# Storing split keys once and repeating their rows at the load

### What does this kernel compute?

```python
# B=4 batches, 512 queries, 1601 keys, 16 heads of width 16, model width 256
x = layernorm(x + banded_attention(x))
q = (x @ Wq.T).reshape(b, 512, 16, 16)
k = (ctx @ Wk.T).reshape(b, 1601, 16, 16)
v = (ctx @ Wv.T).reshape(b, 1601, 16, 16)
product = einsum('bqhd,bkhd->bhqk', q, k)
product = where(mask == 0, -1e20, product) / sqrt(16)
out = einsum('bhqk,bkhd->bqhd', softmax(product), v).reshape(b, 512, 256) @ Wo.T + bo
x = layernorm(x + out)
x = layernorm(x + mixture_of_experts(x))
```

### What was edited?

The DRAM buffer of the keys holds three rows (parts 0, 1, 2) per width index instead of six. A key piece is stored in one transfer of three rows instead of three transfers of three, two and one. A group's keys are loaded in three transfers, which read rows 0 to 2, rows 0 to 1 and row 0 into 48, 32 and 16 partitions. Queries are stored and loaded as before. The waits count accordingly: `stored` sums the transfers of a ring place.

```diff
-K_ROWS = [(0, 3, 0), (3, 2, 0), (5, 1, 0)]
+K_ROWS = [(0, 3), (3, 2), (5, 1)]
 Q_ROWS = [(0, 3, 0), (3, 2, 1), (5, 1, 2)]
...
+def stored(ring, before):
+
+    return sum(16 * (len(Q_ROWS) if PROJ[number % PIECES][0] else 1) for number in range(ring, before, SRING))
...
-    k_dram = nc.dram_tensor("k_dram", (B, ROWS, H, S2), BF16).ap()
+    k_dram = nc.dram_tensor("k_dram", (B, 3 * HD, H, S2), BF16).ap()
...
-                    act.wait_ge(s_store[number % SRING], 16 * 3 * (number // SRING))
+                    act.wait_ge(s_store[number % SRING], stored(number % SRING, number))
...
-            for row, count, part in (Q_ROWS if is_q else K_ROWS):
-                dst = (q_dram if is_q else k_dram)[z:z + 1].rearrange("a (i p) h n -> (a i) (p h) n", p=HD)
+            dst = (q_dram if is_q else k_dram)[z:z + 1].rearrange("a (i p) h n -> (a i) (p h) n", p=HD)
+            for row, count, part in (Q_ROWS if is_q else [(0, 3, 0)]):
...
-                sp.wait_ge(s_store[s], 16 * 3 * len(range(s, PIECES * (z + 1), SRING)))
+                sp.wait_ge(s_store[s], stored(s, PIECES * (z + 1)))
...
-            for dst, src in ((k_aug, k_dram), (q_aug, q_dram)):
-                sp.dma_start(dst[0:ROWS, slot, :, :],
-                             src[z:z + 1, :, g * GH:(g + 1) * GH, :].rearrange("a r h n -> (a r) h n")).then_inc(s_kl[slot], 16)
+            for row, count in K_ROWS:
+                sp.dma_start(k_aug[row * HD:(row + count) * HD, slot, :, :],
+                             k_dram[z:z + 1, 0:count * HD, g * GH:(g + 1) * GH, :].rearrange("a r h n -> (a r) h n")).then_inc(s_kl[slot], 16)
+            sp.dma_start(q_aug[0:ROWS, slot, :, :],
+                         q_dram[z:z + 1, :, g * GH:(g + 1) * GH, :].rearrange("a r h n -> (a r) h n")).then_inc(s_kl[slot], 16)
...
-                pe.wait_ge(s_kl[(group + 2) % SLOTS], 32 * (group // SLOTS + 1))
+                pe.wait_ge(s_kl[(group + 2) % SLOTS], 16 * (len(K_ROWS) + 1) * (group // SLOTS + 1))
```

More of the change, by code:

```diff
@@ L675, in act_step @@
                     for ring in range(SRING):
-                        act.wait_ge(s_store[ring], 16 * 3 * len(range(ring, PIECES * B, SRING)))
+                        act.wait_ge(s_store[ring], stored(ring, PIECES * B))
                 some = slice(rank_tiles(i)[0], rank_tiles(i)[-1] + 1)
```

### What did one profiled run look like?

One profiled execution on the slowest core, in us unless ns is written; L12 is line 12 of the kernel. 1 busy time (PEld: TensorE's weight loads), 2 busy tenths in 40 slices (PEclk: granted clock), 3 DMA queues, 4 the chain that ended last, 5 costly groups with the idle time before them and its releaser, 6 DMA issues. The chain is left out here.

```text
span 1462.6 us, 22666 instructions
## 1 busy us (share of the span) xinstructions
PE 1246.6 (85%) x6759; PEld 642.0 (44%) x6760; DVE 924.7 (63%) x3651; ACT 785.7 (54%) x1497; POOL 501.7 (34%) x434
## 2 busy tenths in 40 slices
PE   6348999989998999999999997698694799999956
PEld 3132343334333343433333242122363788888935
DVE  3319787776787776778777878981440445455538
ACT  2440566656666766656666654478241456656610
POOL 5513004130123130033130000067774477777731
PEclk9675899999999999999999998899897899999969
DMA  7895239667649767459523106047676987777468
GB/s 278 205 285 165 88 129 295 214 208 262 217 155 314 234 216 263 152 208 301 138 66 77 45 15 160 1 164 267 213 273 209 356 281 223 230 239 227 129 243 332
DMA packets 185033, 295.31 MB, mean 202 GB/s; under 512 B 22586, under 2 KB 164677, under 8 KB 182352
## 3 DMA queue, kind: packets, MB, share of 16 engines
q1 hardware_dynamic: 113344, 160.93, 36.6%
q10 hardware_dynamic: 54160, 90.91, 17.6%
q0 software_dynamic: 17408, 42.00, 7.8%
HBM read 139.72 MB, written 162.41 MB: 207 GB/s over the span
## 5 line engine op out<-in xcount | busy, mean ns | idle before, releaser
L1184 ACT ACTIVATE ground<-ps 128x512 f32<-128x512 f32 (+1 forms) x832 | 472.5, 602 | 280.8 <-PE ps L945 278.8
L898 PE MATMUL ps<-ground 96*128 96x401 bf16 (+1 forms) x1024 | 334.3, 354 | 45.8 <-DVE ground L907 33.8
L907 DVE CUSTOM_DVE_ANT_0 ps<-ps,spare 128x401 f32<-128x401 f32 (+1 forms) x512 | 280.0, 604 | 109.5 <-PE ps L898 107.8
L945 PE MATMUL ps<-ground 99*128 99x512 bf16 (+1 forms) x832 | 316.8, 391 | 36.3 <-ACT ground L1184 16.6
L907 DVE CUSTOM_DVE_ANT_0 ps<-ps,ground 128x401 f32<-128x401 f32 (+1 forms) x512 | 279.8, 604 | 89.3 <-PE ps L898 88.2
L898 PEld LDWEIGHTS ps<-ground 96*128 96x128 bf16 x1024 | 101.2, 99 | 331.4 <-DVE ground L907 233.7
L958 PE MATMUL ps<-ground 128*17 128x512 f32 (+1 forms) x1664 | 225.6, 615 | 0.9 <-ACT ground L1184 0.5
L1651 POOL DMA_INDIRECT y_dram<-qk,ground x192 | 190.2, 991 | 92.0 <-ACT qk L1625 47.7
L945 PEld LDWEIGHTS ps<-ground 99*128 99x128 bf16 (+1 forms) x832 | 81.9, 100 | 173.8 <-ACT ground L1184 111.1
L907 DVE DVE_READ_ACCUMULATOR2_ANT ground<- 128x1 f32 x1024 | 144.0, 141 | 0.0
L1625 ACT ACTIVATE qk<-ps,ground 128x256 f32<-128x256 f32 x192 | 82.2, 471 | 105.5 <-PE ps L1531 86.0
(11 more groups left out here) (241 smaller groups left out, 1433.7 us busy)
## 6 DMA issues: line engine op xcount, KB each, us to landing
xs_dram<-no_row ACTq DMA_DIRECT2D x24, 3072.0 KB, 11.7
arena<-xs_dram SPq DMA_DIRECT2D x192, 192.0 KB
ground<-k_dram SPq DMA_DIRECT2D x16, 1200.8 KB, 9.2
ground<-y_dram SPq DMA_DIRECT2D x8, 2048.0 KB, 23.2
ground<-in_mask ACTq DMA_DIRECT2D x16, 800.5 KB, 7.1
arena<-in_mask SPq DMA_DIRECT2D x12, 800.5 KB, 6.7
k_dram<-ground SPq DMA_DIRECT2D x24, 384.0 KB, 6.6
ground<-in_up_w SPq DMA_DIRECT2D x34, 256.0 KB, 6.1
```

Of the source, the lines that this page charges most:

```text
L898: nc.tensor.matmul(ps[:, n % MAX_BANKS, 0:w], q_aug[0:ROWS, (group + 2) % SLOTS, j, t * P:(t + 1) * P], k_aug[0:ROWS, (group + 2) % SLOTS, ...
L907: nc.vector.tensor_tensor_reduce(out=ps[:, n % MAX_BANKS, 0:w], in0=ps[:, n % MAX_BANKS, 0:w], in1=bias[z % 2][:, t, c0:c0 + w], scale=1.0 ...
L945: last = nc.tensor.matmul(ps[0:w, bk, :], k_aug[:, (group + 2) % SLOTS, j, k * P:k * P + w], q_aug[:, (group + 2) % SLOTS, j, :], start=no ...
L1184: nc.scalar.activation(probs[0:KW[k], n % PRING, :], ps[0:KW[k], score_bank(n), :], ACT.Exp, scale=HD ** -0.5).then_inc(S["s_exp"], 1)
```

### What were the times without the change?

| what | value |
|---|---|
| median of 3 executions | 1461.3 us (1460.32 to 1461.97) |
| profiled execution | 1464.36 us, span 1462.6 us |
| TensorE matmuls busy | 1246.6 us, 85% |
| VectorE busy | 924.7 us, 63% |
| ScalarE busy | 785.7 us, 54% |
| GpSimd busy | 501.7 us, 34% |
| DMA traffic | 295.31 MB, mean 202 GB/s |
| HBM written | 162.41 MB |
| mean granted TensorE clock | 0.932 |

### What happened to the run time?

The edit hardly moved the run time (-0.4%).

The changed kernel takes 1453.61 us, the median of five executions (1451.7 to 1458.82), beside 1461.97 us for the kernel before in the same comparison. The ratio is 0.996, with a 95% interval of 0.9941 to 0.9979: 0.4% faster, which is 5.8 us (3.1 to 8.6), while the medians differ by 8.4 us. One of the five executions of the kernel before took 3028.33 us and is left out of the ratio. The profiled execution of the changed kernel took 1458.82 us, the longest of its five, and the two traces differ by 5.6 us in their spans (1462.6 and 1457.0 us).

A forecast was written before the change was run, and what follows sets the result against it. The prediction took the 16 DMA engines to limit the start and TensorE to be busy 280 of 300 us later. From 1461.3 us it took 6 us at the start and 1 us later: about 1454 us, range 1449 to 1460.

The forecast's parts named there:

- 6 us at the start: Before attention can begin: about 7 us from smaller key stores, less 0.8 us for added issues, net about 6 us.
- Most of the 7.3 us of waits goes: At the start, ScalarE's three waits for key stores (3.34, 0.56, 3.43 us) mostly vanish; ScalarE ends about 7 us earlier.
- Two more issues cost 0.8 us: Before the first key group is complete: two added load issues, 0.34 to 0.42 us each; attention still starts 11.7 us after.
- The rival that was named for the other side: Key loads: narrow transfers land some 10 us later at the start, collide behind attention; about 1465 us; slower had chance 0.06.
- Perhaps 1 us later: Behind running attention: of ScalarE's 4.3 us of waits for key stores, perhaps 1 us reaches the end.
- Removed bytes: Key stores: half the bytes go, 768 to 384 KB per wide piece, about 2.5 MB per batch, 9 us of DMA time.

### Why the prediction's number was right and its account was not

The forecast was 1454 us, 1449 to 1460, with 0.82 for faster; measured were 1453.6 us. The sum behind it was 6 us at the start and 1 us later, all from smaller stores. With the other cause removed, the change is worth 3.5 us instead of 7. That the number came out all the same is luck: another cause filled the place of what was missing.

**The main cause of the gain**, and its largest single term, is that two engines stopped meeting. In the kernel before, GpSimd's mask product for batch 1 starts amid VectorE's six small operations on the maxima of group 3; two of them take 4.00 and 1.47 us instead of about 0.2, TensorE waits and its granted clock falls to 0.50 behind it. The change shifts the two against each other, and they miss each other by 0.2 us. With only two waits of GpSimd added, which keep them apart, and nothing of the change, the kernel takes 1454.7 instead of 1461.4 us: 6.7 us. The kernel after with the same waits takes 1451.2 us, so the change itself is worth 3.5 us.

The changed kernel has a smaller collision of its own, 2.33 and 1.24 us at group 0 in its trace, and with the waits it is 2.4 us faster (1453.6 and 1451.2 us, measured in two different comparisons). These two numbers fit, but the trace is of the longest of its five executions, and whether the others collide is not shown. Netted against it, the collisions account for 6.7 - 2.4 = 4.3 us by the medians, beside the change's own 3.5 us. By the ratios to the kernel before (0.996 with the waits alone, 0.996 with the change, 0.9938 with both) it is 2.6 us beside 3.2. So the split of the gain into the two is known only roughly, about half and half; that the stores alone do not make it is clear.

**"Most of the 7.3 us of waits goes, so ScalarE ends about 7 us earlier, and the stores are done 7 to 9 us earlier": failed.** ScalarE's waits for stores did fall from 7.3 to 1.5 us in the start. But the copy of x1, on which the query pieces hang, came only 4.0 us earlier, and the first load 4.7 us. One of the waits had run beside another chain: VectorE's norm of x1 ends about 57 us in both kernels, and ScalarE's wait for VectorE behind it grew from 1.07 to 2.87 us. The waits were added up although a second chain ended near the first of them.

**"Two more issues cost 0.8 us, and attention starts 11.7 us after the first issue": failed too, and it is the term that was most wrong in size.** The 11.7 us became 13.9 us. With full stores and the two engines apart, loads in 48, 32 and 16 partitions took 1461.6 us, one load 1454.7 us and three loads over all 96 partitions 1456.1 us. So splitting the load narrowly costs 6.9 us where 0.8 was put down, and hardly any of it is the number of issues. In the same window the narrow ones moved 194 GB/s with all engines busy, the single one 253. The rival that was named for the other side, narrow transfers that land late and collide with the stores, is thus real, and the sum had no term for it. Its reason, fewer engines at a time, is not what the rows show, since the DMA share is full (1.12). Its price is measured beside full stores; what it is beside the smaller ones no run isolates.

The Trainium skill's page "SBUF — State Buffer" (section "Door 1: The DMA port swizzle") says that a transfer's bandwidth depends on how many of 16 SBUF ports its partitions reach. By its table of ports the three narrow transfers, into partitions 0 to 47, 48 to 79 and 80 to 95, reach eight, eight and four, and partitions 0 to 95 all 16. That would fit 194 against 253 GB/s, but no run here varied the ports alone.

**"Perhaps 1 us later": right in size.** With the engines apart the lead grows from 3.0 us at the first maxima to 4.0 us at the last load of keys. It is a balance of larger terms: with the loads split in both, smaller stores take the kernel from 1461.6 to 1451.2 us, 10.4 us where the forecast had 7 and 1, and the split had cost 6.9.

**Removed bytes: right.** HBM writes fell by 9.84 MB, from 162.41 to 152.57 MB, which is the 2.5 MB per batch of the forecast. What one wide load from the smaller buffer would give was not shown: the kernel tried for it, with a group's 48 stored rows read twice by one transfer, had a DMA share of only 0.13 and took 1577.4 us.

### What carries over to other kernels?

Before a gain is credited to a change, follow the same instructions through both traces and see where the lead is made; here 7.6 us arose within 27 us in which the change does nothing. Where two engines disturb each other, order them by a wait: two waits on a side engine were worth 6.7 us, about twice what the change itself gave. Halve what is written before it is repeated, but try to repeat it with transfers that stay wide in partitions, which no run here managed from the smaller buffer. And add up the waits that a change removes only after looking at what ends next.

### What did the runs show of the hardware?

- VectorE operations of 0.17 to 0.19 us on 16 elements per partition, SBUF to SBUF, take up to 4.04 us while GpSimd makes a product of 128 x 1601 elements in 5.61 us. Not every one is held: under the product at 137.23 us in the kernel after, operations of 2.33 and 1.24 us have one of 0.18 us between them. In all three collisions (the kernel before, the kernel after, and the one with a collision put in at group 0) the first held operation ends 4.15 or 4.16 us after the product's start, and the second 0.04 or 0.05 us after its end. The maxima, which read and write PSUM beside one SBUF operand, are not held: under the same product they take 0.61 to 0.62 us, as elsewhere (`138.35 0.61 DVE L914 CUSTOM_DVE_ANT_0 ps<-ps,spare 128x398 f32<-128x398 f32 x1`). The Trainium skill's page "SBUF — State Buffer" (section "SBUF: two separate sides") says that VectorE, in a two-port mode or with two SBUF inputs, and GpSimd lock a shared port pair for a whole instruction and that the loser waits; by that rule the slowed operation lasts until the product ends, and the trace agrees only in part: with the collision put in at group 0, the 4.04 us operation ended at 143.70 us and a second one at 145.20 us, the product at 145.16 us.
- A stall of TensorE of 3.76 us is followed by a stretch at the clock of 0.50 (320 to 324 us in the kernel before), and the changed kernel gains 7.6 us there, more than the 5.1 us that VectorE's two operations take too long. Behind a stall of 2.32 us the clock is 0.74 from 465 to 470 us.
- Loads in 48, 32 and 16 partitions moved 194 GB/s at a DMA share of 1.12, one in 96 partitions 253 GB/s at 1.08.
- Three loads over all 96 partitions moved 246 GB/s at a share of 1.03.
- A load whose source begins with a repeat of 2 had a DMA share of 0.13, as much as 2 of 16 engines, at 55 GB/s, and made the kernel 7.8% slower.
